# A gated attention and expert block on one core: token scale in the mask instruction, a new opening, an earlier split of the expert weights, another routing order and another result layout

## The chip, the cores and the metric

The kernel runs on one core of a Trainium2 chip, in one launch. The metric is device time in microseconds (us). TensorE is called PE, VectorE DVE, ScalarE ACT, GpSimd POOL, and SyncE SP.

## The reference

1024 tokens (8 sequences of 128) have 256 features each. The context has 64 features for each of 1024 positions.

```
n   = layernorm(x)                                   # no learned scale
q   = n @ Wq.T;  k, v = split(ctx @ Wkv.T)           # 16 heads of 16
att = softmax(where(causal, q @ k.T / 4, -max)) @ v  # per sequence and head
x   = x + tanh(g_xattn) * (att @ Wout.T)
n   = layernorm(x)
p   = softmax(n @ Wr);  w, e = top_k(p, 2);  w = w / sum(w)       # 8 experts
y   = sum over the 2 chosen: w * ((silu(n @ Wg[e]) * (n @ Wu[e])) @ Wd[e])   # F = 256
out = x + tanh(g_ffn) * y
```

## The kernel before, in words

Every engine has its own instruction list, in the order of the code; engines wait for each other on semaphores. A block is one sequence of 128 tokens (NB = 8), a group is four heads of one block (32 groups).

**Opening.** SP loads x by rows (`xs`) and transposed (`xTr`), ACT the weights and the context. The layernorm is not applied to x: its mean is taken out of the query weights (`wqc`, L598), and a token's 1/std (`rstd_x`, a power on POOL, L346) is multiplied into the queries. For that a diagonal of 1/std (L578) is multiplied on PE by a matrix of ones (L819), so that each row holds 1/std by token, ACT copies it (`rrow`, L447), and DVE (first half of the tokens, L593) or POOL (second half, L354) multiplies the queries by it. Keys, queries and values are PE products that ACT and DVE copy out.

**Attention.** A software pipeline of slots `s` (L881 on PE, L461 on ACT, L618 on DVE) works on one group a slot: scores on PE (L838); one DVE instruction a head that adds the mask, negates and takes the row minimum (L613, in `largest`); the exponential on ACT (L478); turning the probabilities on PE (L898); a copy (L486 or L653); the product with the values (L911). Once in four slots a block goes on: its result is turned back (L951), normalised, turned again, copied by ACT (L467), multiplied with Wout (L963) and added to x (L646), and its statistics, top expert values and their positions are taken (L675 to L681). ACT's normalisation of a block for the experts (`norm2`, L502) stands in ACT's list 14 slots behind the block's first group and waits for that block's 1/std, its `shift`, from POOL.

**Split of the weights.** A product in the experts runs as three products of a high and a low part. POOL makes both parts of each expert's weights, three pieces of 512 columns (L361 and L364). SP fetches experts two at a time into `stage`, which first holds xT, the context and Wkv, so the first fetch (L303) waits until the last product that reads them is done (`xr_done`). After expert e comes `root(e - 1)`: 1/std and shift of block e - 1 on POOL (L369 to L373).

**Routing.** DVE turns the top positions into a one-hot choice (L695, L697), PE counts tokens by expert and ranks them, DVE works out for each of 2048 assignments its place and its tile of 128 rows (L704 to L715), one-hot rows by tile (`at_tile`, L716) and by place times the assignment's number (`at_place`, twelve on DVE at L720, four on ACT), and PE multiplies them (L987), which sorts the numbers into 23 tiles. From that come the row numbers `idx` (L731, L733). DVE's list has a wait for POOL's last `shift` (L699) ahead of the routing steps.

**Experts and end.** For each of 23 tiles POOL gathers 128 rows from `xnd` (L397), PE turns them, multiplies with Wg and Wu (L788 to L790 as called by L1026), then Wd, ACT copies out, and POOL scatters the result into `yout` (L407), which is laid out as [choice, token]. At the end SP waits for all scatters, loads `yout` back in six pieces (L322), DVE and, for three blocks, ACT and POOL add the two weighted results to x (L781, L557, L418), and SP stores (L330).

Of the kernel before, what the change touches and what calls it, by code (L numbers as in the profile page):

```python
# [5 lines left out]
ALU = mybir.AluOpType  # L6
# [10 lines left out]
MASKED = -3.0e38  # L17
# [3 lines left out]
def build_gated_block(nc, x, xT, ctx2, Wqr, Wkv2, WoT, Wo, Wgu, Wd, consts, consts16, out):  # L21
# [30 lines left out]
    ROUNDS = (NTILES + 1) // SLOTS  # L52
    QSCALE = HD ** -0.5
    ROUND = 1.5 * 2.0 ** 23
    assert Wkv2.shape == (P, 2 * D) and ctx2.shape == (P, NTOK // 2) and D == KC * P and F2 == 2 * D and NB == 8 and E == 8 and (NTILES + 1) % SLOTS == 0

    with ExitStack() as stack:
# [27 lines left out]
        onesf = sb("onesf", [P, P])  # L85
# [10 lines left out]
        unused = sb("unused", [P, 1 + 2 * SLOTS])  # L96
# [19 lines left out]
        identf = const(P)  # L116
# [4 lines left out]
        less = const(4)  # L121
        rounds = const(E)
        gate = const(2)
        odd_even = const(2)
        mask, identb, before, ones, col_no = (cst16[:, P * k:P * k + P] for k in range(5))
# [12 lines left out]
        diag = oT  # L138

        lT = oT[:, :]  # L140
        rrow = nrm[:, :, :].rearrange("p s w -> p (s w)")
# [31 lines left out]
        yk = kb[:, :, :, :, :].rearrange("p c u i t -> p (c u i t)").rearrange("p (k t d) -> p k t d", k=TOPK, d=D)  # L173
# [5 lines left out]
        in_x = [sem(f"in_x{i}") for i in range(2)]  # L179
        in_xT = [sem(f"in_xT{i}") for i in range(2)]  # L180
        in_q, in_kv, in_const, in_o = (sem("in_" + n) for n in ("q", "kv", "const", "o"))
        mean_of_set, onesf_set, mhalf_set, pads_set = (sem(n) for n in ("mean_of_set", "onesf_set", "mhalf_set", "pads_set"))
        mean_done, wqc_set = sem("mean_done"), sem("wqc_set")
        stats1, aggr1, eps1, rstd1, diag_set, r_done, rrow_set = (
            sem(n) for n in ("stats1", "aggr1", "eps1", "rstd1", "diag_set", "r_done", "rrow_set"))
        k_done, k_act, k_dve = sem("k_done"), sem("k_act"), sem("k_dve")
        q_done, q_set, q_raw, q_scaled = sem("q_done"), sem("q_set"), sem("q_raw"), sem("q_scaled")
# [12 lines left out]
        place_set, distance_set = sem("place_set"), sem("distance_set")  # L200
# [4 lines left out]
        ON_DVE = TOPK * NB - 4  # L205
# [6 lines left out]
        yk_in = [[sem(f"yk_in{k}{q}") for q in range(3)] for k in range(TOPK)]  # L212
# [6 lines left out]
        xT_v = xT.rearrange("(c p) t -> p c t", p=P)  # L219

# [26 lines left out]
        X_LAG, GU_LAG, H_LAG, Y_LAG, SEND_LAG, FREE_LAG = 0, 1, 2, 3, 7, 9  # L247

        def tile_due(i, s, lag):

            return not isinstance(i, int) or 1 <= SLOTS * i + s - lag <= NTILES

        def tile_past(i, s, lag, back):

            return not isinstance(i, int) or SLOTS * i + s - lag > back


        FINAL = [range(0, NB // 2 - 1), range(NB // 2 - 1, NB - 2), range(NB - 2, NB)]
# [3 lines left out]
        ROW_BANK = [6, 7]  # L262
        VALUE_BANK = [7, 6, 2, 3]


# [3 lines left out]
        def _(sp):  # L269
            def load_rows(half):  # L270
                b = slice(half * NB // 2, (half + 1) * NB // 2)
                sp.dma_start(xs[:, b, 0:D], x_v[:, b, :]).then_inc(in_x[half], 16)
# [17 lines left out]
            def load_expert(e):  # L290
                slot = (e + 1) % 2
                sp.dma_start(stage[:, slot, 0:KC * F2].rearrange("p (c n) -> p c n", c=KC),
                             Wgu[e].rearrange("(c p) n -> p c n", p=P)).then_inc(in_w[slot], 16)
                sp.dma_start(stage[:, slot, KC * F2:].rearrange("p (c n) -> p c n", c=KC),
                             Wd[e].rearrange("(c p) n -> p c n", p=P)).then_inc(in_w[slot], 16)
# [816 lines left out]
```

## Time and profile before

| | |
|---|---|
| runs | 195.45, 195.91, 196.35 us, median 195.91 |
| profiled execution | 196.48 us, of which span 194.7 us |
| granted PE clock, mean of the span | 0.905 of full |
| busy share of the span | PE 81%, POOL 61%, DVE 55%, ACT 50% |
| DMA | 20.46 MB, mean 105 GB/s |

The opening lasts to about 27 us, attention to about 100 us, routing to 112 us, the experts to 177 us, and the tail to the end of the span. A busy share over the whole span mixes these; the tables below are by stage. In the rows, `<-` in brackets names what an idle engine waited for, and the number before it how long.

### The profile page before, as it was taken

To read this page: it belongs to the slowest core of one execution; us is meant where nothing else is said; L and a number is where in the kernel's file an instruction comes from. 1 tells how busy PE (TensorE), PEld (TensorE's weight loads), DVE (VectorE), ACT (ScalarE), POOL (GpSimd) and SP (SyncE) were. 2 spreads that over 40 slices of the span, in tenths; PEclk is the share of its full clock that TensorE was granted. 3 is DMA by queue.
4 is the path that set the end of the run, shared out by engine and by line. 5 is a ranking of instruction groups with operands and counts; after the bars stand their busy time and mean duration, and the time that the engine had idled before them with its cause. 6 is when DMAs were issued, how large, how long until landed. Compare 5 with 4: busy or idle time off the path is not lost.

```text
span 194.7 us, 3893 instructions
## 1 busy us (share of the span) xinstructions
PE 156.9 (81%) x1099; PEld 107.4 (55%) x1099; DVE 108.0 (55%) x485; ACT 98.1 (50%) x293; POOL 118.9 (61%) x151
## 2 busy tenths in 40 slices
PE   7798898999999999998440769999999999991000
PEld 6543354465665656665220337888888888871000
DVE  0656545568897988975553924444444444430470
ACT  0084538748777888777104613555444544451120
POOL 1500022289999999999995087477887778334031
PEclk9999699999999999999855589999999999998555
DMA  5690000541350532606001023232333244112892
GB/s 188 251 314 5 5 0 0 173 155 46 117 165 5 184 115 82 188 4 216 0 27 49 10 67 109 66 111 79 111 111 98 93 109 109 54 59 81 255 309 82
DMA packets 14020, 20.46 MB, mean 105 GB/s; under 512 B 1520, under 2 KB 9712, under 8 KB 14000
## 3 DMA queue, kind: packets, MB, share of 16 engines
q1 hardware_dynamic: 11232, 13.38, 20.8%
q0 software_dynamic: 2208, 6.03, 10.1%
q10 hardware_dynamic: 560, 0.79, 1.1%
q8 instruction: 10, 0.16, 0.4%
q14 instruction: 10, 0.08, 0.1%
HBM read 15.09 MB, written 5.11 MB: 104 GB/s over the span
## 4 chain that ended last, share of the span: by engine, by line
PE 41%; POOL 34%; DMA 12%; issue 3%; DVE 3%; ACT 2%; SPq 1%; ACTq 1%; POOLq 0%; DVEq 0%
POOL W L364 16%; POOL W L361 12%; PE ps L788 8%; PE ps L789 8%; PE ps L790 8%; PE ps L813 5%; DMA stage<-ctx 3%; DMA kb<-yout 3%; PE ps L1037 3%; PE ps L1012 2%; POOL rstd L371 2%; PE ps L838 2%; DMA stage<-Wd 2%; DMA qT<-xnd,idx 2%; DVE v L720 1%
## 5 line engine op out<-in xcount | busy, mean ns | idle before, releaser
L613 DVE CUSTOM_DVE_ANT_0 ps<-ps,cst 128x128 f32<-128x128 f32 x128 | 33.2, 321 | 11.8 <-PE ps L838 11.8
L478 ACT ACTIVATE prob<-ps,negm 128x128 f32<-128x128 f32 x128 | 37.1, 394 | 0.0
L364 POOL TENSOR_TENSOR W<-stage,W 128x512 fp32r<-128x512 f32 x24 | 30.5, 1271 | 1.9
L407 POOL DMA_INDIRECT yout<-stage,idx x23 | 22.7, 987 | 13.7 <-ACT stage L549 8.8
L397 POOL DMA_INDIRECT qT<-xnd,idx x23 | 22.4, 975 | 11.8 <-DVE idx L733 6.7
L361 POOL TENSOR_TENSOR W<-stage,one 128x512 fp32r<-128x512 f32 x24 | 25.0, 1043 | 4.5 <-DMA stage<-Wd 4.5
L838 PE MATMUL ps<-kb,qT 32*128 32x256 f32 x128 | 22.7, 430 | 1.6 <-ACT v L440 1.3
L757 DVE TENSOR_TENSOR nrm<-ps,prob 128x256 f32<-128x256 f32 x23 | 9.8, 425 | 22.0 <-ACT prob L536 22.0
L898 PE MATMUL ps<-cst,prob 128*128 128x128 f32 x128 | 20.2, 280 | 0.5 <-ACT prob L478 0.5
L536 ACT ACTIVATE prob<-ps 128x256 f32<-128x256 f32 x23 | 8.8, 384 | 22.5 <-PE ps L790 22.5
L788 PE MATMUL ps<-W,xgT 128*128 x46 | 20.0, 435 | 0.0
L486 ACT COPY pT<-ps 128x512 f32<-128x512 f32 x24 | 14.4, 599 | 9.9 <-PE ps L898 9.8
L898 PEld LDWEIGHTS ps<-cst,prob 128*128 128x128 f32 x128 | 14.4, 141 | 7.7 <-issue 6.2
L789 PE MATMUL ps<-W,xgT 128*128 x46 | 18.1, 394 | 0.0
L790 PE MATMUL ps<-W,xgT 128*128 x46 | 18.1, 394 | 0.0
L613 DVE DVE_READ_ACCUMULATOR2_ANT negm<- 128x1 f32 x128 | 18.0, 140 | 0.0
L748 DVE TENSOR_TENSOR xgT<-ps,xgT 128x256 fp32r<-128x256 f32 x23 | 9.8, 424 | 12.5 <-ACT xgT L528 12.4
L788 PE MATMUL ps<-W,rT 128*128 x46 | 14.9, 324 | 0.1
L346 POOL TENSOR_TENSOR rstd_x<-mv,mhalf 128x4 f32<-128x4 f32 x2 | 2.1, 1032 | 20.5 <-DVE mv L572 20.5
L838 PEld LDWEIGHTS ps<-kb,qT 32*128 32x128 f32 x128 | 9.6, 182 | 8.7 <-issue 4.9
L911 PE MATMUL ps<-pT,v 128*32 128x128 f32 x256 | 13.6, 285 | 0.8 <-DVE oT L629 0.8
L790 PE MATMUL ps<-W,rT 128*128 x46 | 13.0, 282 | 0.0
(130 smaller groups left out, 308.1 us busy)
## 6 DMA issues: line engine op xcount, KB each, us to landing
stage<-Wgu SPq DMA_DIRECT2D x8, 512.0 KB, 3.5
stage<-Wd SPq DMA_DIRECT2D x8, 256.0 KB, 4.0
kb<-yout SPq DMA_DIRECT2D x4, 384.0 KB, 4.9
xs<-x SPq DMA_DIRECT2D x2, 512.0 KB, 3.8
stage<-xT SPq DMA_DIRECT2D x2, 512.0 KB, 5.8
xnd<-nrm SPq DMA_DIRECT2D x8, 128.0 KB, 2.9
out<-xs SPq DMA_DIRECT2D x8, 128.0 KB, 2.0
kb<-yout SPq DMA_DIRECT2D x2, 256.0 KB, 6.6
```

What stands on the lines that cost most here:

```text
L361: nc.gpsimd.tensor_tensor(W[:, e, 0, part], src, one[:, :].to_broadcast([P, PIECE]), ALU.mult).then_inc(w_hi, 1)
L364: nc.gpsimd.tensor_tensor(W[:, e, 1, part], src, f(W[:, e, 0, part]), ALU.subtract).then_inc(w_split, 1)
L397: nc.gpsimd.indirect_dma_start(xg[:, s, :], None, xnd, bass.IndirectOffsetOnAxis(ap=idx[:, 0, SLOTS * i + s:SLOTS * i + s + 1], axis=0)).t ...
L407: nc.gpsimd.indirect_dma_start(yout, bass.IndirectOffsetOnAxis(ap=idx[:, 1, j:j + 1], axis=0), ys[:, n, :], None).then_inc(y_sent[n], 16)
L478: op = nc.scalar.activation(prob[:, n % 2, j * P:(j + 1) * P], ps[:, n % 4, j * P:(j + 1) * P], ACT.Exp, bias=negm[:, n % 4, j:j + 1], sca ...
L486: nc.scalar.copy(pT[:, n % 2, :], ps[:, 4 + n % 2, :]).then_inc(pT_act, 1)
L613: op = nc.vector.tensor_tensor_reduce(head, head, mask, -1.0, -MASKED, ALU.add, ALU.min, negm[:, n % 4, j:j + 1])
L788: nc.tensor.matmul(out_, a_hi, b_hi, start=first, stop=False)
L789: nc.tensor.matmul(out_, a_hi, b_lo, start=False, stop=False)
L790: return nc.tensor.matmul(out_, a_lo, b_hi, start=False, stop=last)
L838: mm = nc.tensor.matmul(ps[:, (first + i) % 4, 2 * P * part:2 * P * part + 2 * P].rearrange("p (h k) -> p h k", h=2), qT[rows, c, bass.ts( ...
L898: mm = nc.tensor.transpose(ps[:, 4 + n % 2, j * P:(j + 1) * P], prob[:, n % 2, j * P:(j + 1) * P], identf)
```

## The change

- DVE's mask instruction takes the token's 1/std (`rstd_x`, one column per block) as its scale. The queries are no longer multiplied: the query weights are negated, and the masked value is +1e30 in place of -3e38. The diagonals, the two products by ones, the row copies and POOL's query multiplies are gone.
- Opening: SP loads xT, Wkv, the small constants and the first two blocks of x, then the rest; ACT loads Wqr, the context and the mask. Statistics come in three parts (blocks 0 to 1, 2 to 3, 4 to 7), the last two in slots 2 and 3. ACT copies the first half's queries and DVE the second half's (slot 1). PE does both first-half queries ahead of the scores and spreads the values over slots. ACT runs one exponential on a constant at its start.
- Experts 0 and 1 are loaded into the place of the last expert's parts, with no wait for `stage`. `root(b)` comes one expert later: after expert e comes `root(e - 2)`.
- Routing: the wait for POOL's last shift stands behind the one-hot rows. The place rows are made in three DVE instructions (5, 5 and 3 of 128 columns) and three pairs on ACT; POOL multiplies `at_tile` by the assignment numbers. The expert number of each tile is worked out after the row numbers.
- `xnd` and `yout` are laid out by token, so that one reload of two blocks has 4 KB in a row per partition. There are four reloads, two from SP's and two from ACT's queue; of each pair of blocks DVE finishes one (SP stores it), and ACT and POOL the other (ACT stores it).
- The loop over tiles is written with one index; its order is the same.

```diff
-MASKED = -3.0e38
+MASKED = 1.0e30
+LARGEST = 3.0e38
...
+    PARTS = [range(0, 2), range(2, 4), range(4, 8)]
...
-        diag = oT
+        early = [W[:, E - 1, i, :].bitcast(F32) for i in range(2)]
...
+            load_turned(0)
+            sp.dma_start(wkv, Wkv2).then_inc(in_kv, 16)
+            sp.dma_start(cst[:, 0:SMALL], consts[:, 0:SMALL]).then_inc(in_small, 16)
             load_rows(0)
-            load_turned(0)
-            sp.dma_start(cst[:, :], consts).then_inc(in_const, 16)
-            sp.dma_start(cst16[:, :], consts16).then_inc(in_const, 16)
 
             sp.wait_ge(in_kv, 32)
             sp.wait_ge(in_xT[0], 16)
+            sp.dma_start(cst[:, SMALL:], consts[:, SMALL:]).then_inc(in_ident, 16)
+            load_turned(1)
             load_rows(1)
-            load_turned(1)
+            load_rows(2)
...
-            sp.wait_ge(xr_done, 1)
             load_expert(0)
             load_expert(1)
-            for e in range(2, E):
+            sp.dma_start(cst16[:, P:], consts16[:, P:]).then_inc(in_rest, 16)
+
+            sp.wait_ge(xr_done, 1)
+            load_expert(2)
+            load_expert(3)
+            for e in range(4, E):
...
+            for part in range(len(PARTS)):
+                root_x(part)
...
-            split_expert(0)
-            for e in range(1, E):
+            for e in range(E):
                 split_expert(e)
-                root(e - 1)
-            root(NB - 1)
+                if e >= 2:
+                    root(e - 2)
+            for b in range(E - 2, NB):
+                root(b)
+
+            pool.wait_ge(same_tile_set, 1)
+            nc.gpsimd.tensor_tensor(at_tile, at_tile, assignment.unsqueeze(2).to_broadcast([P, TOPK * NB, J]), ALU.mult
+                                    ).then_inc(tiles_set, 1)
...
-                    op = nc.vector.tensor_tensor_reduce(head, head, mask, -1.0, -MASKED, ALU.add, ALU.min, negm[:, n % 4, j:j + 1])
+                    op = nc.vector.tensor_tensor_reduce(head, head, mask, rstd_x[:, b, :], LARGEST, ALU.add, ALU.min,
+                                                        negm[:, n % 4, j:j + 1])
...
                 if s == 1:
+                    queries(0)
+                    queries(1)
+                elif s == 2:
                     statistics(1)
-                elif s == 2:
-                    diagonal(1)
+                elif s == 3:
+                    statistics(2)
...
-            for m in range(ON_DVE):
-                nc.vector.tensor_scalar(at_place[:, m, :], col_no, place[:, m:m + 1], assignment[:, m:m + 1],
-                                        ALU.is_equal, ALU.mult).then_inc(places_dve, 1)
+            for m in range(0, ON_DVE, 5):
+                n = min(5, ON_DVE - m)
+                nc.vector.tensor_tensor(at_place[:, m:m + n, :], col_no.unsqueeze(1).to_broadcast([P, n, P]),
+                                        place[:, m:m + n].unsqueeze(2).to_broadcast([P, n, P]), ALU.is_equal).then_inc(places_dve, n)
+
+            dve.wait_ge(shift_done, NB)
+            nc.vector.tensor_tensor(gap[:, :], gap[:, :], rstd[:, :, 0], ALU.mult).then_inc(rt_exp_in, 1)
...
             pe.wait_ge(wqc_set, 1)
             pe.wait_ge(in_xT[0], 16)
             queries(0, 0)
-            pe.wait_ge(onesf_set, 1)
-            inverse_row(0)
             keys(1)
-            pe.wait_ge(rrow_set, 1)
-            values(0)
-            pe.wait_ge(in_const, 32)
+            queries(0, 1)
             pe.wait_ge(k_act, 2)
             pe.wait_ge(k_dve, 2)
-            pe.wait_ge(q_set, 1)
+            pe.wait_ge(q_act, 1)
             scores_first(0)
             scores_rest(0)
-            queries(0, 1)
-            pe.wait_ge(k_act, 4)
-            pe.wait_ge(k_dve, 4)
-            values(1)
+            pe.wait_ge(wqc_set, 2)
+            values(0)
...
+        def reload(eng, q):
+            eng.dma_start(yk[:, 2 * q:2 * q + 2, :, :], yout_v[:, 2 * q:2 * q + 2, :, :]).then_inc(yk_in[q], 16)
...
+            all_sent(act)
+            for q in range(1, NB // 2, 2):
+                reload(act, q)
```

## Rows read from the trace of the kernel before

**Rows 1.** The page, chain that ended last, shares of the span by line.

```profile
POOL W L364 16%; POOL W L361 12%; PE ps L788 8%; PE ps L789 8%; PE ps L790 8%; PE ps L813 5%; DMA stage<-ctx 3%; DMA kb<-yout 3%; PE ps L1037 3%; PE ps L1012 2%; POOL rstd L371 2%; PE ps L838 2%; DMA stage<-Wd 2%; DMA qT<-xnd,idx 2%; DVE v L720 1%
```

**Rows 2.** Stretches: us, then PE, PEld, DVE, ACT, POOL busy, clock, DMA, GB/s.

```profile
20.00:25.00 5.00, 4.88 (x13) 2.12 (x14) 3.18 (x22) 2.17 (x9) 0.29 (x1) 0.66 0.02 5
70.00:80.00 10.00, 9.98 (x95) 6.06 (x93) 8.72 (x52) 7.94 (x26) 9.41 (x14) 1.00 0.31 100
95.00:100.00 5.00, 2.57 (x6) 1.38 (x6) 1.26 (x4) 0.86 (x2) 4.74 (x6) 0.62 0.08 26
185.00:190.00 5.00, 0.00 (x0) 0.00 (x0) 3.71 (x8) 1.02 (x2) 1.66 (x3) 0.50 0.90 308
```

**Rows 3.** The chain in order of time: start us, us, what (POOL's splits).

```profile
39.69 1.05 POOL W L361
...
46.77 1.01 POOL W L361
...
54.70 0.27 POOL shift L373
```

**Rows 4.** Timeline, 86 to 121 us: start, duration, engine, line, output<-inputs.

```profile
95.94 0.60 ACT L502 ACTIVATE nrm<-xs,shift,rstd 128x256 f32<-128x256 f32 x1 [4.04 <-POOL shift L373]
...
100.15 0.16 DVE L681 FIND_INDEX8 top_e<-top,xs 128x8 uint32<-128x8 f32 x1
...
100.77 0.94 DVE L697 TENSOR_TENSOR chosen<-v 128x64 bf16<-128x64 f32 x1
...
102.06 0.39 PE L975 MATMUL ps<-chosen,cst 128*128 128x56 bf16 x7
...
105.36 0.17 DVE L700 TENSOR_TENSOR gap<-gap,rstd 128x8 f32<-128x8 f32 x1 [3.57 <-POOL shift L373]
...
107.24 0.56 DVE L716 TENSOR_TENSOR v<-v,cst 128x384 f16<-128x384 int32 x1
...
111.26 0.18 DVE L730 TENSOR_SCALAR v<-ps 128x24 int32<-128x24 f32 x1
...
111.95 1.22 POOL L397 DMA_INDIRECT qT<-xnd,idx  x1 [6.69 <-DVE idx L733]
...
112.30 0.23 DVE L739 TENSOR_SCALAR v<-gap,tg 128x8 f32<-128x8 f32 x1
```

**Rows 5.** Timeline, the opening, 0 to 31 us, columns as above.

```profile
5.88 1.50 PE L800 MATMUL ps<-mean_of 128*128 128x128 f32 x12
...
8.56 1.13 PE L808 MATMUL ps<-stage 64*128 64x512 f32 x4 [1.18 <-DMA stage<-ctx]
...
9.62 1.98 PE L813 MATMUL ps<-stage,wqc 128*128 128x512 f32 x4
...
14.32 1.47 PE L838 MATMUL ps<-kb,qT 32*128 32x256 f32 x8
...
17.63 1.13 PE L827 MATMUL ps<-stage 64*128 64x256 f32 x8
...
21.69 5.11 PE L813 MATMUL ps<-stage,wqc 128*128 128x512 f32 x8
...
22.74 1.40 DVE L566 BATCH_NORM_STATS2 stat<-xs 128x6 f32<-128x256 f32 x4
...
24.71 1.02 POOL L346 TENSOR_TENSOR rstd_x<-mv,mhalf 128x4 f32<-128x4 f32 x1 [14.87 <-DVE mv L572]
...
26.64 0.60 PE L898 MATMUL ps<-cst,prob 128*128 128x128 f32 x4
...
29.58 0.33 DVE L613 CUSTOM_DVE_ANT_0 ps<-ps,cst 128x128 f32<-128x128 f32 x1
...
30.62 0.69 DVE L653 COPY pT<-ps 128x512 f32<-128x512 f32 x1 [0.41 <-PE ps L898]
```

**Rows 6.** Timeline, the tail, 168 to 196 us, columns as above.

```profile
179.48 3.00 SPq L322 DMA_DIRECT2D kb<-yout  x6
...
188.69 0.51 ACT L557 ACTIVATE stage<-kb,v 128x256 f32<-128x256 f32 x1 [0.82 <-DMA kb<-yout]
```

More of the change, by code:

```diff
@@ L550, in _ @@
-            for i in range(ROUNDS):
-                moe(i, range(SLOTS))
-            moe(ROUNDS, range(Y_LAG))
-            for q, tiles in enumerate(FINAL):
-                t = tiles[-1]
-                act.wait_ge(yk_in[1][q], 16)
-                nc.scalar.activation(ys[:, t, :], yk[:, 1, t, :], ACT.Copy, scale=wk[:, 1, t:t + 1]).then_inc(weighted, 1)
+                nc.scalar.activation(at_place[:, m, :], at_place[:, m, :], ACT.Relu, scale=-1.0, bias=one[:, :]
+                                     ).then_inc(places_act, 1)
@@ new lines, in _, with weigh, store_row @@
+            all_sent(act)
+            for q in range(1, NB // 2, 2):
+                reload(act, q)
+            def weigh(t):
+                act.wait_ge(yk_in[t // 2], 16)
+                nc.scalar.activation(ys[:, t, :], yk[:, t, 1, :], ACT.Copy, scale=wk[:, 1, t:t + 1]).then_inc(weighted, 1)
+            def store_row(t):
+                act.wait_ge(last_done, t // 2 + 1)
+                nc.scalar.dma_start(out_v[:, t, :], xs[:, t, 0:D]).then_inc(out_done, 16)
+            for t in range(1, NB, 2):
+                weigh(t)
+                if t >= 3:
+                    store_row(t - 2)
@@ L559, in _, with statistics @@
+            store_row(NB - 1)
         @block.vector
         def _(dve):
-            def statistics(half):
-                dve.wait_ge(in_x[half], 16)
-                first = half * NB // 2
-                for b in range(first, first + NB // 2):
+            def statistics(part):
+                dve.wait_ge(in_x[part], 16)
+                for b in PARTS[part]:
                     nc.vector.bn_stats(stat[:, b, :], xs[:, b, 0:D]).then_inc(stats1, 1)
-                for b in range(first, first + NB // 2):
+                for b in PARTS[part]:
@@ L784, in _ @@
+            for q in range(NB // 2):
+                dve.wait_ge(yk_in[q], 16)
+                for k, t in ((0, 2 * q + 1), (0, 2 * q), (1, 2 * q)):
+                    if k == 1:
+                        dve.wait_ge(add0_done, 2 * q + 2)
+                    nc.vector.scalar_tensor_tensor(xs[:, t, 0:D], yk[:, t, k, :], wk[:, k, t:t + 1], xs[:, t, 0:D],
+                                                   ALU.mult, ALU.add).then_inc((add0_done, add1_done)[k], 1)
         @block.tensor
         def _(pe):
-            def mm3(out_, a_hi, a_lo, b_hi, b_lo, first, last):
-                nc.tensor.matmul(out_, a_hi, b_hi, start=first, stop=False)
-                nc.tensor.matmul(out_, a_hi, b_lo, start=False, stop=False)
-                return nc.tensor.matmul(out_, a_lo, b_hi, start=False, stop=last)
```

518 lines of the change are left out of this document (241 added, 277 removed).

## The prediction

> **What bounds the kernel now.** I read four views in this order. First the chain of work that ended last [rows 1]: the two lines that split the expert weights on POOL, L361 and L364, hold 28% of the span, more than any matmul line. Then the table of stretches [rows 2]: in 70 to 80 us PE is busy 9.98 of 10 us and DVE 8.72, but from 95 to 100 us PE has 2.57 of 5 us and a granted clock of 0.62, while POOL is busy 4.74. So PE and DVE run out of work there, and POOL does not. Then the chain in order of time [rows 3]: POOL starts to split at 39.69, the second expert at 46.77, so 7.08 us an expert. The second expert and the root behind it end at 54.97, so a root (an add, a power and a product, waits included) is 54.97 - 46.77 - 7.08 = 1.12 us. Last the instructions around the end of attention [rows 4]: ACT stood 4.04 us before the normalisation of block 5 and was let go by POOL's shift at 95.94; the last block's expert choice (FIND_INDEX8) ended at 100.15 + 0.16 = 100.31; then DVE stood 3.57 us for POOL's last root, and only at 105.36 began the routing chain that ends in the first gather at 111.95. POOL's splitting thus sets the time twice: through ACT's queue it holds the last block's attention, and through DVE's queue the routing. Behind the gather come the expert products, PE-bound, and the tail from the first result reload at 179.48 to the span's end at 194.7 is 15.2 us of transfers and adds [rows 6].
>
> **The change part by part.** All sums are made against the profiled execution, 194.7 us of span and 1.78 us around it, 196.48 in all. That lies 0.57 over the median of the runs, 195.91; I take the gain from the median.
>
> *Opening.* The keys start at 8.56, when the context lands, 1.18 us after PE's fillers ended at 5.88 + 1.50 = 7.38 [rows 5]. Ahead of that moment the old order has issued 2.07 MB (x 512 KB, xT 512, Wqr 264, Wkv and context 256 each, constants 266); the new one 1.6 MB, with Wkv and context ahead of x. I let the keys start when the fillers end, at 7.4. From there PE's queue is, with durations of [rows 5]: keys 1.13, queries 1.98, keys 1.13, queries 1.98, first scores 1.47, one values call (half of a 1.1 us group, 0.55), scores 1.47, two values calls 1.1, transposes 0.6, then the second half's queries. Sum 7.4 + 11.4 = 18.8. The second half's queries take 2 x 1.98 at full clock and end at 22.8. Today they take 5.11 us (granted clock 0.66 in 20 to 25 us, between the two levels of 1.2 and 2.4 GHz [rows 2]) and end at 26.80. The two row products, two diagonals, the ACT copies of the row and POOL's multiplies go. The waits that replace them (ACT and DVE now copy the queries) stand behind the same products.
>
> *POOL's start.* Its splits no longer wait for the staging buffer, as experts 0 and 1 come into the last expert's place: 1.5 MB behind some 1.9 MB, issued from about 7.4 us on, so at the 308 GB/s of [rows 2] in by about 19 us, 11 ahead of their use. But POOL now has three powers ahead of the splits, and the third waits for statistics that DVE runs two slots later than today, behind the query copies. DVE's queue from 22.8: last query copy 0.69, four mask instructions 1.1 (0.33 each, overlapping by some 0.08), statistics of two blocks about 1.0, four mask instructions 1.1, copy 0.69, so 27.4. Statistics of four blocks to POOL's start took 24.71 - 22.74 = 1.97, the power 1.02 [rows 5]: POOL splits from 30.4 instead of 39.69, 9.3 us earlier.
>
> *What that is worth.* The roots move too: the root of block e - 2 now follows expert e, not that of block e - 1. Root 5, the one that ACT waited for, has eight splits ahead of it and not seven. It ends at 30.4 + 8 x 7.08 + 6 x 1.12 = 93.8, against 95.9 now: 2.1 of the 9.3 us are left. Attention itself is ready for it: ACT stood 4.04 us already, and comes about 4 us earlier. From that shift to the end of FIND_INDEX8 it was 100.31 - 95.91 = 4.4 (last normalisation, copy, output product at half clock, statistics). I keep it: choice done at 98.2. The two remaining roots follow at once, or in about 1.2 us.
>
> *Routing.* Today the first gather is 111.95 - 100.31 = 11.6 us behind the choice. New, in DVE's order: to the expert counts on PE 2.1 (100.31 to 102.06 + 0.39); then the same instructions as from 105.44, behind the one at 105.36, to at_tile's end at 107.80, 2.4; three batches of one-hot rows. One at_tile instruction of 384 elements took 0.56, so 640 elements at most 0.93, and 0.93 + 0.93 + 0.56 = 2.4. Last products on PE 0.4 (an estimate: sixteen of them ran in the time of today's one-hot rows), the index instructions and POOL's start 0.7 as today (111.26 to 111.95, the expert numbers now behind them). Sum 8.0: gather at 106.2, which is 5.75 us earlier. The new multiply on POOL (384 of 512 elements of 1.27 us, about 0.95) starts when at_tile is done, 2.4 us ahead of its need, so it is hidden. If it is not, it costs up to 0.95. The row stores that the gather also waits for go out behind the last root: today they had 6.6 us from it (105.36 to 111.95) and were not what released the gather; new they have 8.0 - 1.2 = 6.8, so they are the next thing that could be late, by little. The expert numbers have the first gather's flight as cover; without it they cost the 0.9 to 1.2 us of their three instructions.
>
> The trace shows that this cover has a hole: the chosen sum on DVE, 64 elements with two inputs in SBUF, took 0.94 us beside a POOL split [rows 4], longer than the 384 elements of at_tile beside an idle POOL. The Trainium skill, GPSIMD Engine Reference, Key points, says that GpSimd shares its SBUF interfaces with VectorE, with contention above all for DVE instructions with two SBUF inputs; the new batches are of that kind and run beside POOL's new multiply. By the row the path is 0.95 longer at worst. By the rule alone I would get 190.3; it stays inside my range.
>
> *Scale as an operand.* 128 mask instructions take their scale from a column instead of a constant. The trace has no such form. The nearest pair: 0.18 on 24 elements with a constant, 0.23 on 8 elements with a column [rows 4]. Below, 0 (the elements are the same, so no gain). Above, a second pass of 0.25, the spacing of today's. I take 0.07 us, near that pair: 16 a block add 1.1 us, and DVE was free 1.3 of 10 us [rows 2], so it goes into the slack and costs nothing as long as attention stays ahead of root 5.
>
> *Expert products.* Tile order, banks and waits are the same, so 0.
>
> *Tail.* Six reloads on SP become four, two on ACT. All bytes stay (2 MB in, 1 MB out), and in 185 to 190 us the engines were 0.90 busy at 308 GB/s [rows 2]. The last results were in at 188.69 [rows 6], 9.2 us behind the first issue, of which 2.1 MB at that rate are 6.8. Issuing takes 1.0 us instead of 3.0, which bounds the gain at 2.0; POOL's adds grow from three to four, one of 0.9 us between two batches, which bounds a loss at about 1.0. I take 0.8 of gain, since the transfers and not their issue fill that time.
>
> Sum: 5.75 + 0.8 = 6.55. Span 188.1, its own time 189.9, against the median **189.4 us**.
>
> **The rivals.**
> *The start is late.* If DVE's statistics reach POOL 4 us later (second-half queries again at 0.66 clock, 1.2 us; or batches of transposes queued ahead), root 5 ends at 97.8, later than today's 95.9, because of the extra split ahead of it. Gather at 110.2, gain 1.75 + 0.8: 193.4. For: PE was at 0.66 there today. Against: less idle time ahead of it. From a start of 32.5 on, nothing of the early start is left.
> *The mask instruction is slow* (the other side). A column scale costs a second pass, 0.25 us, in DVE's stream. Up to ACT's wait there are about 112 such; 0.08 each is slack, so 112 x 0.17 = 19 us later. Attention has 5.7 us of reserve before root 5, and 6.55 are to be lost: 189.4 + 19 - 5.7 = 202.7. It makes the kernel slower from about 0.19 us an instruction on. For: DVE and PE are both near full in 70 to 80 us. Against: 0.07 in the only pair of rows.
> *The reloads gain nothing.* Two queues share the same engines, so the first two pieces (1 MB) land together, 3.4 us of transfer at 308 GB/s where today's first is 384 KB and 1.2, and the adds start late: 1.0 lost instead of 0.8 won, 191.2. Against: the adds are not what ends last, as DVE was busy 3.71 of 5 us in 185 to 190 [rows 2]. The Trainium skill, DMA: Bandwidth & Descriptors, Queues, rings and completion order, has each engine take turns between queues packet by packet, which is this rival's mechanism; by it alone I get the same 191.2.
>
> **How the numbers follow.** A measurement of this kernel can't tell 0.5%, 1 us, from no change: faster is under 194.9, slower over 196.9. Forecast 0.62 (186.5 to 191.0, T0 of POOL 28.5 to 32 and tail bounds), late start 0.15 (part of it beyond 195), reloads 0.13, slow mask 0.07, all better than thought 0.03. Faster 0.87, same 0.06, slower 0.07. Range 186.0 to 193.5.
>
> **What would show it.** Right: the first L361 split near 30 and an ACT wait for the shift that ends near 93.8; FIND_INDEX8 near 98; first gather 8 us behind it; the mask instruction under 0.4 us; PE gapless behind the gather. Wrong: a first split after 32.5; DVE full and ACT waiting for mask results in 60 to 80 us; the sort on PE waiting for POOL's multiply; first reload landing over 4.5 us after its issue. The whole prediction is wrong if the choice ends after 100.

## The result and the profile after

The kernel after takes 195.06 us (median of 20 executions, 191.92 to 202.09), the kernel before 196.34 (20 executions, 194.72 to 199.54). The ratio is 0.9875, 95% interval 0.9839 to 0.9912: some 1.2% faster, where 189.4 us was forecast. The profiled execution of after has a span of 192.8 us and 194.63 us in all, against 194.7 and 196.48. The ratio leaves out eleven of the 20 executions of after, which lie over 1.5% above its fastest (the five at 200 to 202 us had a mean granted clock of 0.865, the profiled one 0.894); the medians of all executions differ by 0.7% only.

Against the forecast span of 188.1 us, 4.7 us are missing, and three numbers of the profile hold them: the choice ends at 101.77 and not 98.2 (3.6 later), the gather is 7.3 us behind it and not 8.0 (0.7 better), and the tail takes 16.2 us where it took 15.2 and 14.4 were forecast (1.8 worse). The stretch from the gather to the reloads is as forecast, 67.49 us against 67.53.

The profile's chain of work that ended last, by line, to be read beside [rows 1]; what one sees is a row without a POOL split, where L364 and L361 led with 28%:

```profile
PE ps L996 8%; PE ps L997 8%; PE ps L998 8%; PE ps L824 8%; PE ps L953 6%; DVE ps L613 4%; PE ps L883 4%; PE ps L806 4%; DVE xs L780 4%; PE ps L898 3%; PE ps L1029 3%; DMA prob<-Wqr 3%; PE ps L1007 3%; DMA kb<-yout 3%; DVE oT L629 2%
```

The stretches, to be read beside [rows 2] (us, then PE, PEld, DVE, ACT and POOL busy, granted clock, DMA share, GB/s):

```profile
20.00:25.00 5.00, 4.73 (x16) 2.15 (x16) 1.72 (x5) 3.23 (x12) 0.00 (x0) 1.00 0.01 2
30.00:35.00 5.00, 4.69 (x48) 2.38 (x51) 4.63 (x31) 3.73 (x13) 4.41 (x5) 1.00 0.48 153
35.00:40.00 5.00, 4.64 (x34) 3.45 (x34) 3.04 (x15) 1.03 (x4) 4.84 (x5) 0.59 0.46 163
40.00:45.00 5.00, 5.00 (x23) 2.76 (x23) 2.08 (x15) 3.04 (x10) 4.84 (x5) 0.50 0.02 3
45.00:50.00 5.00, 5.00 (x43) 3.19 (x41) 3.77 (x22) 3.20 (x10) 4.84 (x5) 0.89 0.00 0
...
95.00:100.00 5.00, 2.97 (x10) 1.83 (x10) 2.06 (x9) 1.12 (x3) 1.00 (x3) 0.73 0.15 51
```

The half clock that the kernel before has at 20 to 25 us is not there, as the forecast wanted; it comes at 36 to 46 us instead, in the first block's attention, and it is longer: by the shares of the rows some 10 us at 0.50, against some 3.4 in the kernel before. PE is busy throughout, with half the instructions (23 in 5 us, 48 a few us earlier). From 95 to 100 us POOL, 4.74 us busy before, is now at 1.00: it no longer holds the end of attention.

The timeline of the opening and the attention (start us, us, engine, line, output<-inputs, in brackets idle time before and who ended it). `oT` is the copy of a group's result; DVE makes one in each block, so that one sees the blocks' spacing:

```profile
6.00 1.16 PE L843 MATMUL ps<-prob,mean_of 128*128 128x264 f32 x4 [1.25 <-DMA prob<-Wqr]
...
8.43 1.13 PE L801 MATMUL ps<-stage 64*128 64x512 f32 x4
...
20.27 3.67 PE L806 MATMUL ps<-stage,wqc 128*128 128x512 f32 x8 [0.30 <-ACT v L446]
...
31.41 1.03 POOL L364 TENSOR_TENSOR W<-W,one 128x512 fp32r<-128x512 f32 x1
...
34.12 0.69 DVE L629 COPY oT<-ps 128x512 f32<-128x512 f32 x1
...
47.72 0.68 DVE L629 COPY oT<-ps 128x512 f32<-128x512 f32 x1
...
56.09 0.68 DVE L629 COPY oT<-ps 128x512 f32<-128x512 f32 x1
...
94.64 0.60 ACT L498 ACTIVATE nrm<-xs,shift,rstd 128x256 f32<-128x256 f32 x1 [0.90 <-POOL shift L376]
...
95.02 0.68 DVE L629 COPY oT<-ps 128x512 f32<-128x512 f32 x1
...
101.61 0.16 DVE L684 FIND_INDEX8 top_e<-top,xs 128x8 uint32<-128x8 f32 x1
...
102.20 0.23 DVE L700 TENSOR_TENSOR chosen<-v 128x64 bf16<-128x64 f32 x1
...
105.44 1.34 POOL L388 TENSOR_TENSOR v<-v,cst 128x384 f16<-128x384 f16 x1 [2.50 <-DVE v L718]
...
106.85 0.31 PE L978 MATMUL ps<-v 128*128 128x24 f16 x5 [3.61 <-POOL v L388]
...
109.07 1.36 POOL L404 DMA_INDIRECT qT<-xnd,idx  x1 [2.28 <-DVE idx L735]
```

In the kernel before, the copies of the first, second and eighth block:

```profile
37.85 0.68 DVE L629 COPY oT<-ps 128x512 f32<-128x512 f32 x1
...
47.11 0.68 DVE L629 COPY oT<-ps 128x512 f32<-128x512 f32 x1
...
93.17 0.68 DVE L629 COPY oT<-ps 128x512 f32<-128x512 f32 x1
```

The middle blocks are 8.13 us apart there. After is 3.73 us ahead at the first copy, 0.61 behind at the second and 1.85 behind at the eighth: the lead goes in the first block (13.60 us against 9.26), the rest at 0.25 us a block (8.38 against 8.13).

The mask instructions (from 33 to 95 us, first before, then after; line, operation, count, busy us, mean ns), and the additions of after from the reloads to the end:

```profile
L613 DVE CUSTOM_DVE_ANT_0 ps<-ps,cst 128x128 f32<-128x128 f32 x104 | 27.0, 321 | 6.1 <-PE ps L838 6.1
```

```profile
L613 DVE CUSTOM_DVE_ANT_0 ps<-ps,cst,rstd_x 128x128 f32<-128x128 f32 x100 | 29.1, 353 | 5.9 <-PE ps L824 5.9
```

```profile
L780 DVE SCALAR_TENSOR_TENSOR xs<-kb,v,xs 128x256 f32<-128x256 f32 x12 | 7.4, 658 | 9.6 <-DMA kb<-yout 9.5
L418 POOL TENSOR_TENSOR xs<-xs,stage 128x256 f32<-128x256 f32 x4 | 3.2, 794 | 10.5 <-ACT stage L550 7.5 <-DVE xs L780 3.1
```

The tail's timeline, beside [rows 6]:

```profile
176.56 0.80 SPq L276 DMA_DIRECT2D kb<-yout  x2
...
181.53 7.49 DVE L780 SCALAR_TENSOR_TENSOR xs<-kb,v,xs 128x256 f32<-128x256 f32 x12 [9.49 <-DMA kb<-yout]
```

The first addition starts 4.97 us after the first reload's issue (3.05 before), and the twelve additions of DVE take 7.49 us. Eight of them take 0.47 to 0.49 us each, the four that run while POOL adds 0.95 to 1.05.

What ends last are not the stores. Each engine closes its program with a DRAIN, an instruction of its sequencer that is not counted as busy (line, operation, count, ns, start). Before, then after:

```profile
L57 POOLq DRAIN  x1: 4782/4782/4782, 189.7 to 189.7; - x1
```

```profile
L58 POOLq DRAIN  x1: 4605/4605/4605, 188.0 to 188.0; - x1
...
L58 SPq DRAIN  x1: 7/7/7, 191.0 to 191.0; - x1
```

POOL's DRAIN starts with its last addition and ends at 194.4 before and at 192.6 after, some 3.8 us behind that addition's end. In after SP, done with its stores at 191.0, waits for it until the span ends at 192.8.

### The profile page after: what moved, and what is told of

Its sections match the earlier page's. It is cut to its first block, busy times and chain, and to the rows that moved or that the text cites. A ratio compares the mean times of both kernels' runs of the same rounds, so it can differ in the third digit from the quotient of the medians.

```text
span 192.8 us, 3872 instructions
## 1 busy us (share of the span) xinstructions
PE 157.5 (82%) x1094; PEld 108.6 (56%) x1095; DVE 111.8 (58%) x475; ACT 97.5 (51%) x291; POOL 118.4 (61%) x151
## 4 chain that ended last, share of the span: by engine, by line
PE 64%; DVE 19%; DMA 8%; issue 4%; ACT 1%; POOL 1%; DVEq 0%; SPq 0%; ACTq 0%
PE ps L996 8%; PE ps L997 8%; PE ps L998 8%; PE ps L824 8%; PE ps L953 6%; DVE ps L613 4%; PE ps L883 4%; PE ps L806 4%; DVE xs L780 4%; PE ps L898 3%; PE ps L1029 3%; DMA prob<-Wqr 3%; PE ps L1007 3%; DMA kb<-yout 3%; DVE oT L629 2%
## 5 line engine op out<-in xcount | busy, mean ns | idle before, releaser
L613 DVE CUSTOM_DVE_ANT_0 ps<-ps,cst,rstd_x 128x128 f32<-128x128 f32 x128 | 37.2, 354 | 7.9 <-PE ps L824 5.9
L824 PE MATMUL ps<-kb,qT 32*128 32x256 f32 x128 | 23.5, 444 | 0.4 <-ACT prob L475 0.2
L367 POOL TENSOR_TENSOR W<-stage,W 128x512 fp32r<-128x512 f32 x18 | 22.9, 1272 | 1.4
L883 PE MATMUL ps<-cst,prob 128*128 128x128 f32 x128 | 21.2, 290 | 0.0
L883 PEld LDWEIGHTS ps<-cst,prob 128*128 128x128 f32 x128 | 15.2, 147 | 7.5 <-issue 6.5
L364 POOL TENSOR_TENSOR W<-stage,one 128x512 fp32r<-128x512 f32 x18 | 18.7, 1039 | 0.0
L352 POOL TENSOR_TENSOR rstd_x<-mv,mhalf 128x2 f32<-128x2 f32 (+1 forms) x3 | 2.4, 814 | 26.1 <-DVE mv L574 26.1
L898 PE MATMUL ps<-pT,v 128*32 128x128 f32 x256 | 14.1, 293 | 1.1 <-DVE oT L629 1.0
L996 PE MATMUL ps<-W,rT 128*128 x46 | 14.9, 323 | 0.1
L780 DVE SCALAR_TENSOR_TENSOR xs<-kb,v,xs 128x256 f32<-128x256 f32 x12 | 7.4, 658 | 9.6 <-DMA kb<-yout 9.5
```

The costliest lines, as they stand in the source:

```text
L364: nc.gpsimd.tensor_tensor(W[:, e, 0, part], src, one[:, :].to_broadcast([P, PIECE]), ALU.mult).then_inc(w_hi, 1)
L367: nc.gpsimd.tensor_tensor(W[:, e, 1, part], src, f(W[:, e, 0, part]), ALU.subtract).then_inc(w_split, 1)
L613: op = nc.vector.tensor_tensor_reduce(head, head, mask, rstd_x[:, b, :], LARGEST, ALU.add, ALU.min, negm[:, n % 4, j:j + 1])
L824: mm = nc.tensor.matmul(ps[:, (first + i) % 4, 2 * P * part:2 * P * part + 2 * P].rearrange("p (h k) -> p h k", h=2), qT[rows, c, bass.ts( ...
L883: mm = nc.tensor.transpose(ps[:, 4 + n % 2, j * P:(j + 1) * P], prob[:, n % 2, j * P:(j + 1) * P], identf)
L898: mm = nc.tensor.matmul(ps[VW * j:VW * j + VW, 6, g * P:(g + 1) * P], v[:, b, GH * g + j, :], pT[:, n % 2, j * P:(j + 1) * P], start=True, ...
```

## The experiments

The theory after the comparison had two parts. *In front*: the choice waits for whichever is later, the attention (slowed by the stretch at half clock wherever it falls, and by the mask's operand) or POOL's fifth root. *Behind*: DVE and POOL adding at once get in each other's way, and two queues make the first reload late. POOL's DRAIN was not in the theory. The rivals are in the expectations.

**The mask's scale as a constant.**

```
- op = nc.vector.tensor_tensor_reduce(head, head, mask, rstd_x[:, b, :], LARGEST, ALU.add, ALU.min,
+ op = nc.vector.tensor_tensor_reduce(head, head, mask, 1.0, LARGEST, ALU.add, ALU.min,
```

> The changed kernel with the constant 1.0 as scale of the mask instruction in place of the token's 1/std, which so is left out of the scores; all else as in the changed kernel. Theory (the column scale stretches every block, as DVE now paces attention): spacing of two mask instructions 0.25 us instead of 0.27, a block 8.13 us instead of 8.38, the last expert choice about 1.5 us earlier than 101.8. Rival (the operand costs nothing that matters, attention is late from the low PE clock at 36 to 46 us alone): spacing may fall, a block stays at 8.38 or the choice moves under 0.4 us.

193.29 us (4 executions), ratio 0.9808 [0.9705, 0.9912]. The result copies of its second and third block:

```profile
46.09 0.69 DVE L629 COPY oT<-ps 128x512 f32<-128x512 f32 x1
...
54.22 0.69 DVE L629 COPY oT<-ps 128x512 f32<-128x512 f32 x1
```

The blocks are 8.13 us apart again, so the operand's price is real. But the choice ended at 101.74, as before the edit: in this execution PE's keys started at 10.09 and not 8.43, the half clock came at 20 to 24 us (granted clock 0.61), POOL started at 34.16 instead of 31.41, and ACT was held by POOL:

```profile
97.37 0.60 ACT L498 ACTIVATE nrm<-xs,shift,rstd 128x256 f32<-128x256 f32 x1 [5.20 <-POOL shift L376]
...
101.58 0.16 DVE L684 FIND_INDEX8 top_e<-top,xs 128x8 uint32<-128x8 f32 x1
```

**Fillers on PE.** Four idle products in slot 4 and six in slot 6:

```
+ def fillers(products):
+     for _ in range(products):
+         nc.tensor.matmul(ps[:, 7, 2 * E:BANK], identb, cst16[:, 0:BANK - 2 * E], start=True, stop=True)
...
+ fillers(4)    # slot 4
+ fillers(6)    # slot 6
```

> The changed kernel with ten products on PE that nothing reads, four ahead of the router strips in slot 4 and six ahead of the small products in slot 6. Theory (attention lost its lead because PE's granted clock fell to 0.50 from 36 to 46 us): the clock stays at 1.0 there, the second block's copy of its result comes at about 44.5 instead of 47.7, and since POOL's roots then end last, the choice ends near 98.5 to 99 and the time falls by 2 to 3 us. Rival (the fall comes at a set time or from something else than a thin stream of products): the clock falls anyway and the time grows by the fillers' 2 us.

192.59 us, ratio 0.9777 [0.9691, 0.9863]; 36 to 48 us ran at full clock, but 20 to 24 us at 0.62, ahead of the fillers, so this profile doesn't show that they kept the clock up. What they cost can be read: the first block took 10.70 us, and 9.55 in the next experiment's profile, also at full clock and without them. POOL started at 34.15, ACT's shift came at 97.39, the choice ended at 101.55: the same end by the same late root.

**All additions on DVE**, none on ACT and POOL.

```
- for k, t in ((0, 2 * q + 1), (0, 2 * q), (1, 2 * q)):
+ for k, t in ((0, 2 * q), (0, 2 * q + 1), (1, 2 * q), (1, 2 * q + 1)):
...
- nc.gpsimd.tensor_tensor(xs[:, t, 0:D], xs[:, t, 0:D], ys[:, t, :], ALU.add)
```

> The changed kernel with all 16 result adds on DVE, none on ACT and POOL. Theory (POOL's add makes DVE's next add take 1.05 us instead of 0.48, as both read two inputs from SBUF): no add over 0.5 us, 16 of them in 7.0 us in place of 12 in 7.5, and the tail 0.5 us shorter. Rival (the long adds wait for data still arriving): long adds stay and the tail is 1.9 us longer by four more adds.

Median 195.19 us of four executions (190.33 to 199.75), too scattered for a ratio. The profile is plain: the tail took 13.85 us instead of 16.24, 2.4 less where 0.5 was forecast. DVE's group of additions, and POOL's DRAIN:

```profile
L769 DVE SCALAR_TENSOR_TENSOR xs<-kb,v,xs 128x256 f32<-128x256 f32 x16 | 6.8, 481 | 9.4 <-DMA kb<-yout 9.3
```

```profile
L58 POOLq DRAIN  x1: 5283/5283/5283, 173.7 to 173.7; - x1
```

Sixteen additions alone take less than twelve beside POOL's four, 481 ns each and not 658 on average. But that is the small part: the first addition came 0.2 us earlier, and the additions took 6.92 us in all and not 7.49. The other 1.6 us lie behind the last addition: POOL's DRAIN now follows its last scatter, ends at 179.0 and is hidden, so that the span ends 2.2 us behind DVE's last addition and not 3.8. Help from a second engine lengthened the tail by 2.4 us, mostly by what that engine still had to do at its end.

**The kernel before with two waits moved**: DVE's wait for the last shift and ACT's exponential of the ratio stand behind the one-hot rows.

```
- dve.wait_ge(shift_done, NB)            # ahead of the ranking
- nc.vector.tensor_tensor(gap[:, :], gap[:, :], rstd[:, :, 0], ALU.mult).then_inc(rt_exp_in, 1)
...
+ dve.wait_ge(shift_done, NB)            # behind the at_place loop
+ nc.vector.tensor_tensor(gap[:, :], gap[:, :], rstd[:, :, 0], ALU.mult).then_inc(rt_exp_in, 1)
```

> The kernel before with two moves alone: DVE's wait for POOL's last shift (and the product behind it) stands behind the one-hot rows, and ACT makes its place rows ahead of the ratio's exponential. Theory (the routing wait was worth 3.3 to 4.3 us by itself): first gather near 108 to 109 instead of 111.95, and the time falls by 2.5 to 3.5 us. Rival (with POOL's splits still running to 104 us, DVE's two-input instructions are held by them and the gain is mostly lost): gather after 110.5.

193.99 us, ratio 0.9887 [0.9793, 0.9982]: by the ratio these lines alone give about what the whole change gives, though the interval is wide.

```profile
100.29 0.16 DVE L681 FIND_INDEX8 top_e<-top,xs 128x8 uint32<-128x8 f32 x1
100.90 0.94 DVE L697 TENSOR_TENSOR chosen<-v 128x64 bf16<-128x64 f32 x1
...
109.84 1.22 POOL L397 DMA_INDIRECT qT<-xnd,idx  x1 [4.42 <-DVE idx L733]
```

The choice ends as before, the gather comes 2.1 us earlier, between what theory and rival had forecast; what is late next is `chosen` beside a POOL split (0.94 us; 0.23 in after, where no split runs) and ACT's four one-hot rows, which run to 108.77.

**Statistics early**, on DVE, ahead of the copies of the second half's queries:

```
  if s == 1:
+     statistics(1)
+     statistics(2)
      queries(0)
      queries(1)
- elif s == 2:
-     statistics(1)
- elif s == 3:
-     statistics(2)
```

> The kernel after, with one thing moved on VectorE: the moments and the 1/std of the first blocks stand ahead of the two copies of the second half's queries instead of behind them, so that GpSimd's splits no longer wait for TensorE's queries. Theory (after a slow stretch of TensorE ahead of 25 us, GpSimd's late start sets the choice, by way of the root that stands last in its splits): the splits start at 23 to 25 us instead of 31.4 to 34.6, the fifth shift comes without a wait of ScalarE for it, the choice ends at 98 to 100 instead of 101.8, the first gather lands at 105.5 to 107.5 instead of 109.1, and the time falls by 2 to 4 us against the kernel after. Rival (TensorE's own chain of the attention sets the choice, whatever GpSimd does): the choice ends within 0.5 us of 101.8 and the time within 0.5 us of the kernel after. Second rival (the mask instruction's 0.25 us a block is the bound from there on): a start 7 us earlier, and the blocks still 8.38 us apart.

193.11 us, ratio 0.9897 [0.9821, 0.9974]; its profiled execution 190.28, a span of 188.5.

```profile
23.46 1.04 POOL L364 TENSOR_TENSOR W<-W,one 128x512 fp32r<-128x512 f32 x1
...
97.60 0.16 DVE L682 FIND_INDEX8 top_e<-top,xs 128x8 uint32<-128x8 f32 x1
...
105.05 1.36 POOL L404 DMA_INDIRECT qT<-xnd,idx  x1 [2.28 <-DVE idx L733]
```

POOL starts 8 us earlier, ACT's wait is gone, and choice (97.76) and gather land near where the forecast had put them (98.2 and 106.2). But little of that is POOL's start. The slow stretch came at 18 to 22 us and was about as long as before's; the first block, at full clock, took 9.54 us and not 13.60, and from the eighth copy to the choice it was 5.6 us and not 6.8, as the clock fell 4.9 us behind that copy and not 2.3. With its first copy 1.2 us later than after's, that is all of the 4.0 us. At after's shift (94.64) and 4.37 us from there, the choice would have ended at 99.0, so the earlier start is worth some 1.2 us of it (an estimate). By the ratio the kernel gains no more than after does; four executions don't settle it.

**Roots as before**, on POOL:

```
- if e >= 2:
-     root(e - 2)
- for b in range(E - 2, NB):
-     root(b)
+ if e >= 1:
+     root(e - 1)
+ root(NB - 1)
```

> The kernel after, with GpSimd's roots where the kernel before has them: the root of a block behind the split of the next expert, not one split later. Theory (the split put ahead of the fifth root delays the choice where the start is late): the fifth shift is there about 7 us earlier, ScalarE's wait for it is gone, and the choice ends 1 to 2.5 us ahead of 101.8 where the splits start at 34 us, and within 0.5 us where they start at 31.4 us. Rival (the attention sets the choice): no change beyond 0.5 us in the choice; time within 0.5 us of the kernel after.

Median 195.5 us of ten executions (189.01 to 202.05), no ratio. Its profile is the clean test of the extra split, as POOL started at 34.50, as late as in the first three experiments:

```profile
6.00 2.13 PE L842 MATMUL ps<-prob,mean_of 128*128 128x264 f32 x4 [1.24 <-DMA prob<-Wqr]
...
10.34 1.13 PE L800 MATMUL ps<-stage 64*128 64x512 f32 x4
...
34.50 1.03 POOL L364 TENSOR_TENSOR W<-W,one 128x512 fp32r<-128x512 f32 x1
...
92.69 0.60 ACT L497 ACTIVATE nrm<-xs,shift,rstd 128x256 f32<-128x256 f32 x1
...
99.49 0.16 DVE L683 FIND_INDEX8 top_e<-top,xs 128x8 uint32<-128x8 f32 x1
```

No wait ahead of the block's normalisation at 92.69, and the choice ends at 99.65 where the other late starts gave 101.55 to 101.89.

The first two rows show why POOL is late here. The same four products on the router and query weights start at 6.00 as in after, but take 2.13 us and not 1.16, and the keys start 1.9 us later. Eight of the twelve experiments' profiles have this slow opening, with keys at 10.0 to 10.5, among them the first three; after and the four others have not (8.3 to 8.5). The rows put the granted clock at 1.00 there in both kinds; what makes the difference is not shown. It is also what parts this choice from that of the early statistics: 1.89 us later keys, 1.89 us later choice.

**Statistics early and additions on DVE together, then with one reload queue too.** The second one's edit beyond those shown:

```
- for q in range(0, NB // 2, 2):
+ for q in range(NB // 2):
      reload(sp, q)
- for q in range(1, NB // 2, 2):
-     reload(act, q)
```

> The kernel after with two changes together: the first blocks' statistics ahead of the second half's query copies, and all 16 additions of the tail on VectorE with nothing beside them on GpSimd and ScalarE. If the two causes (late splits in front, two engines adding at once behind) are separate, their gains add up: 2 to 4 us of the one and 2.4 us of the other (tail 13.9 us from the issue of the reloads instead of 16.2), a span of 186 to 189 us. Rival (attention-bound in front): only the tail's 2.4 us, a span of 190 to 191 us.

> As the kernel with both changes, with all four reloads on one queue in their order instead of two queues. Theory (two queues share the DMA engines and so their first transfers land late together): the first reload lands 3.0 to 3.5 us after its issue instead of 4.9, the additions start 1.5 us earlier and the end comes 0.5 to 1.5 us earlier. Rival (the tail is bound by the last transfer, or by VectorE's additions behind it, whatever the order): the end stays within 0.4 us.

190.76 us (187.88 to 199.67) and 191.17 (187.08 to 198.57), four executions each, no ratios. The choice of the first ended at 100.41 and not at 97.76, as its first slow stretch was longer (to 24.8 us; first copy 1.5 us later) and PE fell to half clock in the last block (0.52 in 96 to 98 us; 1.1 us more from the eighth copy to the choice); its tail took 13.9 us. Of the second, whose profile ran at 0.50 a second time, from 42 to 64 us, only the tail is read:

```profile
184.06 1.74 SPq L276 DMA_DIRECT2D kb<-yout  x4
187.50 7.12 DVE L763 SCALAR_TENSOR_TENSOR xs<-kb,v,xs 128x256 f32<-128x256 f32 x16 [7.97 <-DMA kb<-yout]
```

The first addition starts 3.44 us after the issue, not 4.80 as with two queues (175.12 to 179.92), and the tail takes 12.74 us: 1.1 less. In the three later profiles with one queue it takes 12.7 to 13.1.

**All mends together, with and without the ten fillers**: early statistics, roots as before, additions on DVE, one reload queue. No edit is new.

> The kernel after with all the mends at once: the early statistics, the roots one split earlier, all 16 additions on VectorE, the four reloads on one queue, and ten more fillers on TensorE in slots 4 and 6. If the causes are separate, the choice ends near 97.8 us as with the early statistics alone, the first gather lands near 105, the reloads are issued near 172.5 and the tail takes 12.7 us as with one queue: a span near 185 us and a time near 187 us, 4 to 5 % below the kernel before. Theory on the fillers: with more work on TensorE ahead of 40 us there is no second stretch at a granted clock of 0.50, so that no execution lies beyond 195 us. Rival: the fillers only take time (ten products of about 0.2 us at full clock) and the second stretch comes as often as without them.

> The same without the ten fillers: a span near 185 us where TensorE's clock falls only once ahead of 25 us. By the theory on the fillers some of its executions lie 8 to 10 us higher, by a second stretch at 0.50 between 36 and 60 us; by its rival the two kernels spread alike.

With fillers 189.71 us (188.17 to 192.29, six executions), ratio 0.9666 [0.9599, 0.9733]; without, 192.61 (189.88 to 198.77), 0.9756 [0.9671, 0.9840]. The first beats both the kernel before and after. The stretch where they differ, first with fillers, then without:

```profile
40.00:44.00 4.00, 3.37 (x32) 2.52 (x31) 2.50 (x13) 0.05 (x1) 0.00 (x0) 1.00 0.31 112
```

```profile
40.00:44.00 4.00, 4.00 (x23) 2.15 (x21) 2.80 (x15) 1.42 (x5) 0.00 (x0) 0.51 0.04 11
```

Of the ten executions with fillers, here and in the second experiment, none had a mean clock under 0.919; of the six without, four had 0.90 or less, and one of these lay beyond 195 us. That fits the theory on the fillers, but the two intervals overlap. The forecast span near 185 us was missed: the profiled executions have 190.5 and 191.8. With fillers the choice ended at 102.83 and not 97.8. Against the profile with early statistics the first copy is 2.7 us later (keys at 10.12), the first block takes 1.2 us more (the fillers), and from the eighth copy to the choice it is 1.2 us more (half clock): 5.1 in all. So in this profile the mends in front gained nothing against after, whose choice ended at 101.77; its shorter span comes from the tail, 12.7 us instead of 16.2.

**One part undone.** After, with the lines of the fourth experiment moved the other way: DVE's wait and ACT's exponential ahead of the one-hot rows again.

> The kernel after with one part of the change undone: VectorE's wait for the last shift, and ScalarE's exponential of the ratio behind it, stand ahead of the one-hot rows again, as before. If these two moves carry the routing's gain (as the kernel before with them alone had its first gather 2.1 us earlier), the first gather lands 9.0 to 9.7 us behind the choice instead of 7.3, and the time grows by 1.5 to 2.5 us against the kernel after: no faster than the kernel before. Rival (the batched one-hot rows and the products that went carry it): the gather stays within 0.5 us of 7.3 behind the choice.

194.66 us, ratio 0.9899 [0.9809, 0.9989]. The rival held:

```profile
101.97 0.16 DVE L684 FIND_INDEX8 top_e<-top,xs 128x8 uint32<-128x8 f32 x1
...
103.41 0.17 DVE L703 TENSOR_TENSOR gap<-gap,rstd 128x8 f32<-128x8 f32 x1 [0.53 <-POOL shift L376]
...
109.48 1.36 POOL L404 DMA_INDIRECT qT<-xnd,idx  x1 [2.28 <-DVE idx L735]
```

The gather is 7.35 us behind the choice. The wait is worth 0.53 us with POOL's splits finished early, not 3.57 [rows 4]. So the moved wait and the early POOL cure one wait between them: with an early POOL the moved wait is worth nothing at the gather, and in the kernel before it gave by itself some 2.2 of the routing's 4.3 us.

**All mends and fillers, with the scale a constant**, by the edit of the first experiment.

> The kernel with all the mends and the ten fillers, and the mask instruction's scale a constant 1.0 again (1/std of the token is left out of the scores). There the attention sets the choice and not GpSimd, so the price of the column operand should show: blocks 8.13 us apart instead of 8.38, the choice 1.5 to 2.0 us earlier behind the first block's result copy, and the time 0.8 to 1.0 % below the kernel with all the mends (0.9666 of the kernel before), near 0.958. Rival (the blocks are then bound by TensorE or GpSimd): blocks 8.13 us apart, choice within 0.5 us of 64.8 us behind the first copy, and no gain in time.

189.83 us, ratio 0.9622 [0.9569, 0.9675]. The result copies are 8.13 us apart again (65.04 and 73.17). The stretch from 60 to 80 us, first with the operand (all mends and fillers), then without:

```profile
60.00:80.00 20.00, 19.22 (x172) 11.57 (x173) 17.59 (x99) 15.77 (x51) 18.69 (x22) 1.00 0.41 135
```

```profile
60.00:80.00 20.00, 19.94 (x177) 12.14 (x178) 16.60 (x102) 16.25 (x52) 19.02 (x22) 1.00 0.40 131
```

With the operand the copies are 8.38 us apart, and PE is busy 19.22 of those 20 us; without it PE is full. From the first copy to the eighth it is 56.53 us here and 58.02 with the operand: 1.5 us. The choice is even 62.1 us behind the first copy and not 64.8, as here the last block ran at full clock. In the time the two kernels can't be told apart, where 0.958 was forecast.

## Why the prediction was wrong

*Right.* The second half's queries ran at full clock and POOL left its wait for the staging buffer: its splits started at 31.41, 30.4 forecast, and the fifth shift let ACT go at 94.64, 93.8 forecast. That 1 us is the opening's: the keys started at 8.43 and not 7.4, as the products on the query weights now come at 6.00 (4.89 before) and PE's fillers end behind them. The routing took 7.3 us, 8.0 forecast; `chosen` no longer ran beside a split, which is worth 0.7. The expert products did not change. One piece of it was wrong: POOL's multiply was not hidden, as it took 1.34 us and not 0.95 and PE waited for it.

*The step that failed: "Attention itself is ready for it" and, resting on it, "I keep it: choice done at 98.2".* The choice ended after 100, which the prediction had named as the sign that it is wrong as a whole. Only 0.90 of ACT's 4.04 us of waiting were left, so from there on the attention and not POOL set the choice, 7.1 us behind that shift and not 4.4. Of the 3.6 us that the choice is late, 0.8 are the shift's and 2.7 the attention's. It had lost its lead in the first block, at a granted clock of 0.50 that the forecast had counted as saved when it left 20 to 25 us: 13.60 us from first copy to second, and 9.54 or 9.55 in four profiles of kernels that are the same there and ran it at full clock. The traces show the slow stretch moved, not removed, and three times as long: 21 to 25 us before, 36 to 46 after. The profiles of all experiments have one that begins between 17 and 21 us; three have a second, from 38 to 41 us on.

In four profiles the rival "the start is late" is what happened: POOL started at 34.2 to 34.6. In the three of them with the roots one split later the fifth shift came at 97.4 to 97.8 (the rival's price for that root, 97.8, was right) and the choice ended at 101.6 to 101.9; in the fourth, moving the roots back took 2 us off. Its cause was only in part the one that it named: with the early stretch alone (the run with one part undone) POOL started at 32.44, 1.0 us behind after, and the rest is the slow opening. So the two ways to a choice near 101.8, each found in these runs, have different causes, and the agreement of the numbers is chance.

*"It goes into the slack and costs nothing."* The scale's operand cost 0.02 us an instruction (their spacing went from 0.25 to 0.27 us), below the 0.07 taken, and yet the blocks came 0.25 us further apart: DVE's idle time was not slack. That PE and DVE hand work to each other is the likely reason, and not shown by itself. From the first copy to the eighth the pair of kernels with all mends shows 1.5 us.

*The tail, the mis-sized term: 0.8 of gain against 1.0 of loss.* The rival "the reloads gain nothing" was right in its mechanism: the first reload was in after 4.97 us (its sign was 4.5), and one queue brought back 0.8 to 1.2 us. The Trainium skill, DMA: Bandwidth & Descriptors, Queues, rings and completion order, has each engine take turns between queues, and the runs agree. That its price fits the tail's 1.0 us is in part luck, since two things that the prediction gave no price acted too, DVE's additions slowed by POOL's and POOL's DRAIN. It read the tail as transfers and adds, but in both kernels the last 4.1 us of the span lie behind POOL's last addition, most of it POOL's DRAIN; that addition ended 12.2 us behind the first issue, 11.1 before, which is the whole of it. So "the adds are not what ends last" was wrong: POOL's part in them, with its DRAIN, cost 2.4 us. The sharing of SBUF interfaces that the Trainium skill's GPSIMD Engine Reference, Key points, states, was weighed at the routing alone and not at the tail, where four additions of DVE took 0.95 to 1.05 us instead of 0.48. At the routing it agrees too: the second batch of one-hot rows, begun while POOL's multiply ran, took 1.46 us, the first, begun ahead of it, 0.82.

*Open:* what starts a stretch at half clock and decides whether a second follows, and what makes the opening slow in some executions. The stretches came at different places in kernels that are nearly alike, with PE at least 4.6 of 5 us busy in the rows shown of the first 50 us; no run here controls them, and the fillers' part rests on the spread of 16 executions (none beyond 195 us, counting the last run), not on a trace.

## What to carry to other kernels

An early start is worth only what the next-latest chain leaves of it, so work out that chain's own time too, and don't count a slow-clock stretch as gone because its place will change. Two moves that cure the same wait don't add up: price each with the other done. Before handing part of a short tail to a second engine, look whether both read SBUF at once, since the bound engine may slow down by more than it hands over, and what that engine still has to do behind its last instruction: a view of busy time alone doesn't show it.

## What the runs showed of the hardware

- A DVE addition with two SBUF inputs (128x256) took 481 ns alone; of twelve in a tail with four POOL additions of the same size, those four that ran beside one took 947 to 1048 ns.
- POOL's closing DRAIN ended 3.8 us behind the end of POOL's last instruction (before, after, and all additions on DVE), and the program ended with it where it came last.
- The 64-element `chosen` took 0.94 us beside a POOL split (128x512) and 0.23 beside a one-column power of POOL.
- A scale from a column instead of a constant made the mask instruction 353 ns and not 321 (before, the same stretch), and the blocks, of 16 each, 0.25 us longer.
- Four reloads of 512 KB: the first addition started 3.4 to 4.0 us after the issue on one queue (four profiles), 4.7 to 5.0 on two (after and seven profiles).
- Four products of PE (128x264, float32) took 1.16 us in some executions and 2.13 in others at the same place, where the rows have a granted clock of 1.00.
